# Adjacency tiles loaded in pairs: half as many transfers with rows twice as long, in a graph attention kernel

### What does this kernel compute?

```python
h = jnp.maximum(_layernorm(x), 0.0)
Wx = logmap0(h, c)[:, 1:] @ W_gcn
tmp = jnp.concatenate([jnp.zeros((N, 1)), Wx], axis=1)
h = logmap0(proj(expmap0(tmp, c), c), c) @ W_att
e = h @ a_att[:F_] + (h @ a_att[F_:]).T
att = jax.nn.softmax(jnp.where(adj > 0, e, MASK_FILL), axis=1)
emb = proj(jax.nn.elu(att @ h), c)
out = x + expmap0(jax.nn.sigmoid(logmap0(emb, c)), c)
```

### What does the change do?

On the host, tiles are put together two by two, so that in HBM partition `p` of a pair holds both tiles' 2048 int32 one behind the other. One transfer loads a pair into two neighbouring slots: 128 rows of 16 KB read and 8 KB written. There are 10 semaphores for the pairs of slots in place of 20 for the slots, and VectorE waits for the pair before either of its tiles. A pair's load waits until both old tiles of its slots are masked. The last pair is loaded as its first tile, with a semaphore of its own, and four pieces of its second tile, with rows as long as before. The other path's views follow the new layout.

```diff
+    pairs = adj_t.rearrange("t p (g n) -> t p g n", g=2)
...
-        raw_in = [sem(f"raw_in{s}") for s in range(SLOTS)]
+        raw_in = [sem(f"raw_in{s}") for s in range(SLOTS // 2)]
+        single_in = sem("single_in")
...
-            def load(tile):
-                eng.dma_start(raw[:, tile % SLOTS, :], adj_t[tile]).then_inc(raw_in[tile % SLOTS], 16)
-
-
-            for tile in range(2):
-                load(tile)
+            def load_pair(pair):
+                slot = pair % (SLOTS // 2)
+                eng.dma_start(raw[:, 2 * slot:2 * slot + 2, :], pairs[pair]).then_inc(raw_in[slot], 16)
+
+
+            load_pair(0)
             eng.wait_ge(x_in[1], 16)
-            for tile in range(2, SLOTS):
-                load(tile)
-            for tile in range(SLOTS, TILES - 1):
-                eng.wait_ge(masked, tile - SLOTS + 1)
-                load(tile)
+            for pair in range(1, SLOTS // 2):
+                load_pair(pair)
+            for pair in range(SLOTS // 2, TILES // 2 - 1):
+                eng.wait_ge(masked, 2 * pair + 2 - SLOTS)
+                load_pair(pair)
 
 
             last = TILES - 1
             eng.wait_ge(masked, last - SLOTS + 1)
+            eng.dma_start(raw[:, (last - 1) % SLOTS, :], pairs[last // 2][:, 0, :]).then_inc(single_in, 16)
             for j in range(PER[-1]):
                 part = slice(j * CHUNK[-1] * P, (j + 1) * CHUNK[-1] * P)
-                eng.dma_start(raw[:, last % SLOTS, part], adj_t[last][:, part]).then_inc(piece_in[j], 16)
+                eng.dma_start(raw[:, last % SLOTS, part], pairs[last // 2][:, 1, part]).then_inc(piece_in[j], 16)
...
                 tile = TILE0[c_i] + k
-                if tile < TILES - 1:
-                    eng.wait_ge(raw_in[tile % SLOTS], 16 * (tile // SLOTS + 1))
+                if tile == TILES - 2:
+                    eng.wait_ge(single_in, 16)
+                elif tile < TILES - 2:
+                    eng.wait_ge(raw_in[tile % SLOTS // 2], 16 * (tile // SLOTS + 1))
...
-        "adj_t": _np.concatenate(tiles),
+        "adj_t": _np.concatenate(tiles).reshape(TILES // 2, 2, P, TILE).transpose(0, 2, 1, 3).reshape(
+            TILES // 2, P, 2 * TILE),
```

More of the change, by code:

```diff
@@ L106, in build @@
     out_blocks = out.rearrange("(p b) d -> p b d", b=NB)
-    wide_quarters = adj_t.rearrange("t p (j s q i) -> t s q p j i", j=2, s=2, q=2)
-    slim_quarters = adj_t.rearrange("t p (s j q i) -> t s q p j i", s=2, j=2, q=2)
+    wide_quarters = adj_t.rearrange("t p (g j s q i) -> t g s q p j i", g=2, j=2, s=2, q=2)
+    slim_quarters = adj_t.rearrange("t p (g s j q i) -> t g s q p j i", g=2, s=2, j=2, q=2)
+    pairs = adj_t.rearrange("t p (g n) -> t p g n", g=2)
     with ExitStack() as ctx:
@@ L298, in unit @@
                 def unit(u, pieces):
[L301 to L304, removed]
+                    with eng.Fori(0, WT // 2) as k:
+                        for g in range(2):
+                            eng.wait_ge(g_free, k * 2 + (u * WT + g + 1))
+                            for q in range(2):
+                                eng.dma_start(rawG[:, :, q * 256:(q + 1) * 256], pieces(k, g, q)).then_inc(g_raw, 16)
                     stored_rows(u)
@@ L313, in _ @@
                     for h in range(2):
-                        unit(c * 2 + h, lambda k, q: wide_quarters[c * WT + k, h, q])
+                        unit(c * 2 + h, lambda k, g, q: wide_quarters[c * (WT // 2) + k, g, h, q])
                 for c in (3, 4):
                     u = 2 * WIDE_N + c - 3
-                    with eng.Fori(0, COUNT[c]) as k:
-                        for side in range(2):
-                            eng.wait_ge(g_free, k * 2 + (u * WT + side + 1))
+                    with eng.Fori(0, COUNT[c] // 2) as k:
+                        for g, side in ((0, 0), (0, 1), (1, 0), (1, 1)):
+                            eng.wait_ge(g_free, k * 4 + (u * WT + 2 * g + side + 1))
                             for q in range(2):
                                 eng.dma_start(rawG[:, :, q * 256:(q + 1) * 256],
-                                              slim_quarters[k + TILE0[c], side, q]).then_inc(g_raw, 16)
+                                              slim_quarters[k + TILE0[c] // 2, g, side, q]).then_inc(g_raw, 16)
                     eng.wait_ge(g_dve, u * NV + NV)
```

### What does the profiler show before the change?

One profiled execution on the slowest core, in us unless ns is written; L12 is line 12 of the kernel. 1 busy time (PEld: TensorE's weight loads), 2 busy tenths in 40 slices (PEclk: granted clock), 3 DMA queues, 4 the chain that ended last, 5 costly groups with the idle time before them and its releaser, 6 DMA issues.

```text
span 187.1 us, 2684 instructions
## 1 busy us (share of the span) xinstructions
PE 149.8 (80%) x780; PEld 84.1 (45%) x780; DVE 127.8 (68%) x493; ACT 85.9 (46%) x344; POOL 60.3 (32%) x123
## 2 busy tenths in 40 slices
PE   0489998049999999999999999999898988784000
PEld 0379998024556555654444454444353333231000
DVE  0799994779999640089829579737788448684742
ACT  2147998149600000326880226790235596156550
POOL 4496000004888421034502824610003304610400
PEclk9999999955999999999999999999999999999555
DMA  4999999999999999999999999999999999977011
GB/s 136 331 260 212 215 215 215 210 215 212 215 212 213 215 214 216 208 215 213 213 215 214 214 214 215 211 215 213 214 212 216 211 212 216 210 129 300 36 56 58
DMA packets 11103, 38.06 MB, mean 203 GB/s; under 512 B 1232, under 2 KB 1872, under 8 KB 11088
## 3 DMA queue, kind: packets, MB, share of 16 engines
q0 software_dynamic: 9648, 33.56, 89.8%
q1 hardware_dynamic: 1296, 4.19, 6.0%
q10 hardware_dynamic: 144, 0.13, 0.3%
HBM read 69.34 MB, written 2.10 MB: 382 GB/s over the span
## 4 chain that ended last, share of the span: by engine, by line
PE 49%; DMA 27%; ACT 9%; DVE 9%; issue 2%; POOL 1%; DVEq 0%
PE acc L1078 39%; DMA raw<-in_adj_t_dram 25%; PE spare L1065 3%; DMA xs<-in_x_dram 3%; ACT acc L913 2%; PE Z L1027 2%; PE acc L1027 2%; DVE masks L669 2%; PE acc L1018 2%; DVE z L677 1%; PE Z L1010 1%; ACT split L922 1%; ACT E L550 1%; DVE masks L807 1%; PE Z L609 1%
## 5 line engine op out<-in xcount | busy, mean ns | idle before, releaser
L1078 PE MATMUL acc<-masks,split 128*128 128x512 bf16 x512 | 117.2, 384 | 5.4 <-DVE masks L807 5.4
L1078 PEld LDWEIGHTS acc<-masks,split 128*128 128x128 f16 x512 | 50.2, 101 | 64.3 <-DVE masks L807 9.2
L807 DVE TENSOR_SCALAR masks<-raw,w_bf 128x1024 bf16<-128x1024 bf16 (+1 forms) x160 | 59.5, 431 | 16.2 <-DMA raw<-in_adj_t_dram 12.2
L624 POOL DMA_DIRECT2D raw<-in_adj_t_dram x63 | 45.4, 742 | 72.9 <-DVE masks L807 64.8
L550 ACT ACTIVATE E<-y 128x127 f32<-128x127 f32 x60 | 17.7, 299 | 7.3 <-DVE y L387 7.1
L373 DVE RECIPROCAL s_rden<-Z 128x4 f32<-128x4 f32 (+1 forms) x10 | 1.7, 176 | 17.4 <-PE Z L609 17.4
L557 ACT ACTIVATE accS<-acc,hmean 128x512 f32<-128x512 f32 (+1 forms) x10 | 5.5, 597 | 16.6 <-PE acc L1078 16.6
L977 ACT ACTIVATE hmean<-spare 128x1 f32<-128x1 f32 x1 | 0.2, 172 | 27.6 <-PE spare L1065 27.6
L550 ACT ACTIVATION_READ_ACCUMULATOR E<-y 128x1 f32 x60 | 11.4, 190 | 0.0
L1065 PEld LDWEIGHTS spare<-c_gr,H 128*128 128x128 f32 x64 | 10.1, 200 | 2.5 <-issue 0.3
L582 ACT ACTIVATE y<-y,s_f 128x128 f32<-128x128 f32 x32 | 9.9, 390 | 2.9 <-DVE s_f L419 1.7
(11 more groups left out here) (156 smaller groups left out, 147.1 us busy)
## 6 DMA issues: line engine op xcount, KB each, us to landing
raw<-in_adj_t_dram POOLq DMA_DIRECT2D x63, 512.0 KB, 32.9
xs<-in_x_dram SPq DMA_DIRECT2D x4, 512.0 KB, 7.2
out_dram<-xs SPq DMA_DIRECT2D x3, 512.0 KB, 3.6
raw<-in_adj_t_dram POOLq DMA_DIRECT2D x4, 128.0 KB, 46.3
out_dram<-xs SPq DMA_DIRECT2D x2, 256.0 KB, 2.4
masks<-in_weights_dram ACTq DMA_DIRECT2D x1, 128.5 KB, 5.2
```

The costliest lines, as they stand in the source:

```text
L624: eng.dma_start(raw[:, tile % SLOTS, :], adj_t[tile]).then_inc(raw_in[tile % SLOTS], 16)
L807: ins = eng.tensor_scalar(out=by_block(masks, tile % MASKS, c_i)[:, j, :], in0=by_block(raw, tile % SLOTS, c_i)[:, j, :], scalar1=0.0, sca ...
L1078: ins = nc.tensor.matmul(sums[c_i][:, I], part[:, b, :], m[:, I], start=(part is hi and b == 0), stop=(part is lo and b == NB - 1))
```

### How long did it take before?

| | |
|---|---|
| median of 3 executions | 188.8 us (188.65 to 188.87) |
| profiled execution, own time | 188.9 us |
| its span | 187.1 us |
| busy TensorE (matmul), VectorE, ScalarE, GpSimd | 149.8, 127.8, 85.9, 60.3 us |
| adjacency queue: packets, bytes written | 9648, 33.56 MB |
| transfers of a whole tile | 63, 512 KB written each, median 32.9 us from issue to landing |
| transfers of a piece | 4, 128 KB written each |
| VectorE's idle time ended by an adjacency transfer | 12.2 us in 15 waits |
| shares of the chain that ended last | TensorE 49%, transfers 27%, ScalarE 9%, VectorE 9% |

### What was predicted before the run?

The prediction took the adjacency stream to bound the kernel: 188.8 us, less 1.5 for fewer packets, plus 1.95 for waiting for the pair, gives 189.25 us. It predicted 189.2 us, range 187.4 to 190.9.

### Did it help?

The kernel needs nearly the same time, 0.17% more.

The changed kernel takes 1.0017 times as long as the kernel before (95% interval 1.0009 to 1.0025), which at 188.81 us is 0.32 us more (0.17 to 0.47). Of its 22 executions 12 took 192.76 to 193.55 us, at a lower mean granted clock, so that its plain median is 192.88 us; the ratio compares the other ten (188.87 to 189.51 us) with the 22 of the kernel before (188.51 to 189.26 us). The profiled execution is one of the ten: 189.51 us, span 187.7 us.

A forecast was written before the change was run, and what follows sets the result against it.

The forecast's parts named there:

- The stream sets the end: At the kernel's end: adjacency transfers set the pace, 2.46 us a tile; TensorE waits too, so a faster stream ends sooner.
- Fewer packets save 1.5 us: In the adjacency stream: pairs save 4.5 packets per tile and engine, 25 ns, over 62 tiles about 1.5 us.
- Waiting for the pair costs 1.95 us: Near the end: tile 60 comes only with tile 61, masked 2.44 us later, so tile 62 starts about 1.95 us later.
- TensorE needs the same time behind it: After tile 62's mask starts: TensorE needs the same 3.63 us as before for the last two tiles.

### Why was the prediction right?

The time moved as forecast, up by 0.32 us (0.17 to 0.47) where 0.45 was the sum, because two effects of opposite sign nearly cancel: the stream of adjacency tiles brings tile 61 1.43 us sooner (161.87 us instead of 163.30), and near the end VectorE waits for a whole pair, which costs 1.77 us. Point by point:

- *The stream sets the end.* Shown, in that what the stream gains reaches the end when no pair is waited for there. With the last six whole tiles of the pairs loaded singly, tile 62 was masked when it landed, 1.36 us sooner than before in the profiled execution, and the kernel took 0.9961 times as long as before (0.9944 to 0.9978).
- *Fewer packets save 1.5 us.* The total was right, 1.43 us, but by luck. The forecast put 5.5 ns on each packet (the profile counts one for a row and one for closing a transfer on an engine), rows and closing packets alike, from the four pieces of the last tile. With pairs loaded by one transfer each but with the rows of before, tile 61 landed at 162.69 us, against 163.30 before and 161.87 with long rows. So halving the transfers brought 0.61 us (where 5.5 ns each would make 0.17) and the longer rows 0.82 us (where they would make 1.36): about 20 ns for a transfer on each engine and 3.3 ns for a row, both worked out from these differences. The forecast was thus 0.44 us too low for the transfers and 0.54 us too high for the rows, and the two errors nearly cancel. The Trainium skill (DMA: Bandwidth & Descriptors, "Anatomy of one DMA") calls the semaphore write that closes a transfer about one cycle, "essentially free". The 20 ns are what a whole transfer costs an engine in this stream; which part of it is that write no run here shows.
- *Waiting for the pair costs 1.95 us.* The mechanism is shown by itself: the kernel before, with tile 60 made to wait for tile 61, masked tile 62 1.77 us later and took 1.0111 times as long (1.0088 to 1.0134). The size was a little too large: the forecast took off the two idle times between tiles 60 and 62 (0.23 and 0.27 us) from 4.90 us, and VectorE did the same work in 4.23 us, not 4.40.
- *TensorE needs the same time behind it.* Right: 3.63 us for the last two tiles before and after.
- *What the forecast did not see: a late start.* With adjacency rows of 16 KB beside the 4 KB rows of x, the last quarter of x landed at 18.87 us, where before VectorE began on it at 15.70 without a wait, and the first mask came 2.78 us later. It is the rows, not the larger transfers: with pairs in rows of 8 KB the first mask was at 40.86 us, against 40.45 before. The Trainium skill (DMA: Bandwidth & Descriptors, "Queues, rings and completion order") says that an engine serves its queues in turn, a packet at a time; the trace agrees in that longer rows on one queue delayed the other, but does not show the turns. The late start is no part of the 0.32 us, which compare ten of the changed kernel's executions: with the first five pairs loaded as single tiles the first mask was back at 40.51 us, and the kernel took 1.0027 times as long as before (1.0016 to 1.0038), no less than with the late start. VectorE's waits for adjacency transfers took up the delay: 12.2 us before, 7.0 us with the late start, 12.7 us with the first five pairs single. That it costs nothing at all is not shown. Times of 192.7 us and more, beyond the range of the forecast, were measured only with kernels whose last quarter of x came late, in 16 of their 31 executions (12 of 22 of the changed kernel), and in none of the 61 executions of the kernels that had it on time, the kernel before among them. Why is open, for no trace of such an execution of the changed kernel was taken.

The main cause of the small change is thus that the gain of the longer transfers is spent in the last pair waited for as a whole. With single tiles at the end and beside x, and pairs between, the kernel took 0.9945 times as long as the kernel before (0.9925 to 0.9964). How much the earlier start adds to that stays open.

### What carries over to other kernels?

Merging transfers on a stream that bounds a kernel bought a small saving over the whole stream here (1.43 us), and cost a wait for a whole transfer at the point where the consumer must finish (1.77 us): work out both, and keep the small transfers for the last few tiles, not only the last one. Keep long rows away from the time when another queue loads what everything waits for. A delay that idle time absorbs is still to be read from the trace, for the idle time that it uses up (here 12.2 us down to 7.0) is gone for the next one.

### What did the runs show of the hardware that was not expected?

- Merging transfers and lengthening rows helped separately, also from transfers of 512 KB with rows of 4 KB written: tile 61 landed 0.61 us sooner for 31 transfers fewer on each engine, and a further 0.82 us sooner for 248 rows fewer.
- In the run that issued the second to tenth pair after the first quarter of x, waits of TensorE of 3.15 and 3.35 us were each followed by a granted clock of 0.50 (1.2 GHz) while TensorE was busy throughout (24 to 26 us and 160 to 162 us). In the profiled execution of the changed kernel the waits at the same places were 2.71 us (to 21.71) and 1.42 us (to 154.32), and the granted clock behind them stayed at 1.00 (2.4 GHz; 22 to 24 us and 156 to 158 us).
